# Both sets of small stores of the maximum put ahead of the last three first-layer weight loads in the DMA queue

## The chip, the cores and the metric

The kernel runs on the 8 cores of one Trainium2 chip. Each core takes 4 of the 32 batch rows and does the whole decoder layer for them; the cores don't talk to each other. The time is that of the device in microseconds (us), and it is the time of the slowest core. The kernel before has a median of 288.13 us over 3 runs (287.73 to 289.01).

## The reference, cut to what matters

The input x is (32, 128, 512) in 32-bit floats. Three sub-layers follow each other, each on a layer norm of x and added to it:

```python
x = x + attn(layernorm(x), W_in, b_in, W_out, b_out, gamma, beta)   # gated by cosine similarity of K and V
x = x + xattn(layernorm(x), ctx_512, ctx_512)                       # softmax attention, 32 query heads, 8 key heads, 16 wide
x = x + ffn(layernorm(x), W_r, b_r, W1, b1, W2, b2, A1, B1, A2, B2) # top 2 of 8 experts as low-rank adapters, D 512, F 2048
```

The change touches two things of it. The cross attention is

```python
scores = einsum('bkgsd,bktd->bkgst', qh, kh) / sqrt(16)
attn = softmax(scores, axis=-1)
out = einsum('bkgst,bktd->bkgsd', attn, vh)
```

and the feed-forward part begins with `base1 = x @ W1.T + b1`, whose weights W1 (512 x 2048) are the "first-layer weights".

## The kernel before, in words

A core works its 4 batch rows as two groups of two (g = 0 and 1; b is the row in a group). The stages of the two groups are interleaved: while group 0 is in its attention, group 1 is still in its projections. Every engine has one program written out in a fixed order and runs it strictly in that order; semaphores join the engines. All bulk transfers and the small stores go through one queue, that of SyncE (SPq), also in fixed order: a wait in it holds back everything that stands behind it.

Weights arrive as 32-bit pieces in staging places, and each is split into two 16-bit halves: ScalarE makes the high half (`high_weights`, line 698; the row names `w<-hs` when the piece is one of W1), and VectorE the low half (`low_weights`, line 936), or GpSimd for two of the pieces (line 540). A piece can be loaded only when the halves of the piece that had its place before are made. There are 21 pieces. W_OUT is 8. Piece 12 holds B1, and pieces 13 to 16 hold W1, 512 rows in four pieces of 128 x 2048 (1 MB each). The last three of them are W_OUT + 6, 7 and 8, that is pieces 14, 15 and 16. Pieces 14 and 16 use the same place, and 13 and 15 share the other one, so the load of 15 waits for GpSimd's low half of 13, and the load of 16 for VectorE's low half of 14. Pieces 17 to 20 are W2; their loads wait until group 1 has its x after the first sub-layer (`x1_rdy`).

The softmax needs the maximum of each query's scores ahead of the exponentials. For each batch row TensorE computes scores (line 1556), VectorE takes the maximum (line 1044, `negm`), TensorE turns it (line 1534), and VectorE splits it in two 16-bit parts (lines 1050 and 1051, `mT`). Four small DMAs of 4 KB each (`store_max`, line 460) write these parts into free rows of the queries, so that the second computation of the scores (`shifted_scores`, line 1571) has the maximum subtracted. The queries of batch row 0 of group 0 lie in a tile that the rows name KV, those of batch row 1 in ffn_scratch. ScalarE then takes the exponentials (line 775), casts every second one (line 783) and VectorE or GpSimd make the rest (lines 1060, 1062 and 607); TensorE multiplies with the values (lines 1594 to 1596).

ScalarE's order around this place is: high half of 14, high half of 15, exponential of heads 0, a product, exponential 1, and so on; the high half of 16 stands behind exponential 5. VectorE's order is: last maximum of batch row 1, its split, low half of 14, then the halves of the exponentials, with the low half of 15 behind n = 2 and that of 16 behind n = 10. TensorE turns the maximum of batch row 1 before its first shifted scores. GpSimd adds an output bias (line 564) for group 1 just before the low halves of the exponentials.

Of the kernel before, what the change touches and what calls it, by code (L numbers as in the profile page):

```python
# [98 lines left out]
def build(nc, x_d, keys_d, ctx_d, kconst_d, w_in_d, cols_d, b_kv_d, w_out_d, b_out_d,  # L99
          a1r_d, b_r_d, w1t_d, w2t_d, b2_d, b1t_d, a2t_d, b2t_d, rope_d, kd_d, out_d):  # L100
    ctx = ExitStack()
    with ctx:
# [296 lines left out]
        W_OUT = 2 * KC  # L399
# [6 lines left out]
        def staged(i, rows=P):  # L406

            shape = pieces[i][1]
            place, first, _ = stages[slot_of[i]]
            v = places[place][0:rows, first:first + int(np.prod(shape))]  # L410
            return v.rearrange("p (a n) -> p a n", a=shape[0]) if len(shape) == 2 else v
# [5 lines left out]
        def split_before(i):  # L417

            place, first, n = stages[slot_of[i]]
            return max((j + 1 for j in range(i) for q, f, m in [stages[slot_of[j]]]  # L420
                        if q == place and f < first + n and first < f + m), default=0)

        def wait_split(eng, n):

            by_pool = sum(i < n for i in POOL_PIECES)
            if n > by_pool:
                eng.wait_ge(s_lo, n - by_pool)
            if by_pool:
                eng.wait_ge(s_lo_p, by_pool)
# [5 lines left out]
        @block.sync  # L435
        def _(sp):
            def load_piece(i):
                if i >= BEFORE_W2:

                    sp.wait_ge(x1_rdy.sem, x1_rdy.count(NG - 1))  # L440
                if split_before(i):

                    wait_split(sp, split_before(i))
                for (r0, r1), src in pieces[i][0]:
                    sp.dma_start(staged(i)[r0:r1], src).then_inc(s_stage[slot_of[i]], 16)

            def spread_keys(g):

                for a in range(2):
                    for i, part in enumerate((0, 0, 1)):  # L450
                        at = a * SLOT + i * DH
                        sp.dma_start(kx[at:at + DH, :, :, a, :],
                                     kd_d[part, g * GB:(g + 1) * GB].rearrange("b (g d) t -> d b g t", d=DH)).then_inc(kx_in.sem, 16)

            def store_max(g, b):
                sp.wait_ge(mT_rdy.sem, mT_rdy.count(g, b + 1))
                for a in range(2):
                    for i in range(2):
                        at = a * SLOT + 3 * DH + i
                        sp.dma_start(QxT[g][b][at:at + 1, :, :], mT[a * PAIRS:(a + 1) * PAIRS, b, i, :]).then_inc(mT_in[b].sem, 16)  # L460

            sp.dma_start(cols[:, :], cols_d).then_inc(s_cols, 16)
            sp.dma_start(X[:, 0, :, :], x_d[0:GB].rearrange("b s d -> s b d")).then_inc(x_in[0], 16)
            for i in range(KC):
                load_piece(i)
                if i == 1:
                    sp.dma_start(X[:, 1, :, :], x_d[GB:2 * GB].rearrange("b s d -> s b d")).then_inc(x_in[1], 16)
            sp.dma_start(bkv[:, :], b_kv_d.partition_broadcast(P)).then_inc(s_bkv, 16)
            for i in range(KC, W_OUT):
                load_piece(i)  # L470
            sp.dma_start(rope[:, :, :], rope_d).then_inc(s_rope, 16)
            load_piece(W_OUT)
            sp.dma_start(keys[:, :, :], keys_d.rearrange("b n t -> n b t")).then_inc(s_kc, 16)
            sp.dma_start(bout[:, :], b_out_d.partition_broadcast(P)).then_inc(s_rows, 16)
            sp.dma_start(b2b[:, :], b2_d.partition_broadcast(P)).then_inc(s_rows, 16)
            sp.dma_start(brb[:, :], b_r_d.partition_broadcast(P)).then_inc(s_rows, 16)
            for i in range(W_OUT + 1, W_OUT + 6):
                load_piece(i)

            sp.wait_ge(s_khi, 1)  # L480
            sp.wait_ge(s_klo, 1)
            sp.dma_start(kd_d.rearrange("a b n t -> n a b t"), khl[:, :, :, :]).then_inc(s_kd, 16)
            sp.dma_start(vst[:, :, :], ctx_d[0:GB].rearrange("b t n -> t b n")).then_inc(v_in.sem, 16)

            sp.wait_ge(s_pconst, N_PCONST)
            for a in range(2):
                at = a * SLOT + 3 * DH
                sp.dma_start(kx[at:at + DH, :, :, a, :], kconst_d).then_inc(s_kconst, 16)

            sp.wait_ge(s_kd, 16)  # L490
            spread_keys(0)
            load_piece(W_OUT + 6)
            store_max(0, 0)
            load_piece(W_OUT + 7)
            store_max(0, 1)
            load_piece(W_OUT + 8)

            sp.wait_ge(v_lo.sem, v_lo.count(0))
            sp.dma_start(vst[:, :, :], ctx_d[GB:2 * GB].rearrange("b t n -> t b n")).then_inc(v_in.sem, 16)

            sp.wait_ge(st_ps.sem, st_ps.count(0))
            spread_keys(1)
            for i in range(BEFORE_W2, n_pieces):
                load_piece(i)
            for b in range(GB):
                store_max(1, b)
            for g in range(NG):
                for b in range(GB):
                    sp.wait_ge(out_rdy.sem, out_rdy.count(g, b + 1))
                    sp.dma_start(out_d[g * GB + b], OUT[:, b, :]).then_inc(out_st.sem, 16)  # L510

            sp.wait_ge(out_st.sem, out_st.count(NG - 1))
# [1436 lines left out]
```

## Time and profile before

| | us |
|---|---|
| median of 3 runs | 288.13 |
| the profiled execution | 287.05 |
| its span, slowest core (1) | 285.1 |
| spans of the 8 cores | 276.1 to 285.1 |
| TensorE matmul busy | 225.2 (79%) |
| VectorE busy | 216.0 (76%) |
| ScalarE busy | 150.3 (53%) |
| GpSimd busy | 111.7 (39%) |
| DMA queue 1, share of 16 engines | 24.3% |

The span runs from the first to the last instruction of a core. No engine is busy all the time; the engines hand work to each other, and where one of them waits, the others soon wait too. So the chain of waits tells more than the shares. Times in the rows are counted from the start of the span.

### The profile page before, as it was taken

What the parts mean: (1) busy time and instruction counts of PE and PEld (TensorE: products, weight loads), DVE (VectorE), ACT (ScalarE), POOL (GpSimd) and SP (SyncE); (2) the same over time, 40 slices, a digit from 0 to 9 for tenths busy, and PEclk for the clock granted to TensorE, in tenths of its full rate; (3) what the DMA queues carried; (4) which work ended last, traced back from release to release, by engine and by line L of the source; (5) the groups of instructions that cost most, each with busy time, mean ns of one, the idle gap of its engine ahead of it and who ended that gap; (6) DMA issues with size and microseconds to landing.
All of it is one profiled execution on the core that took longest, in us unless ns stands there. A gap on an engine that the chain in (4) does not pass through costs nothing.

```text
span 285.1 us, 5561 instructions; the slowest of 8 cores (276.1 to 285.1 us)
## 1 busy us (share of the span) xinstructions
PE 225.2 (79%) x2070; PEld 152.5 (53%) x2070; DVE 216.0 (76%) x416; ACT 150.3 (53%) x294; POOL 111.7 (39%) x130
## 2 busy tenths in 40 slices
PE   7674996797644496889678986969779979999993
PEld 7633563255512254378567763536535756777751
DVE  2779897789989999786799989787973656544463
ACT  2682863858548762135977655557500445444440
POOL 1695398289997343120212123354610012111120
PEclk9995989799955557799999998899959999999997
DMA  6998319750034002059022000000000100000002
GB/s 180 321 317 215 60 17 244 168 146 2 16 135 168 0 2 55 2 136 277 33 68 81 4 1 6 0 0 2 3 11 28 38 0 3 2 0 2 0 0 76
DMA packets 15722, 20.12 MB, mean 71 GB/s; under 512 B 8784, under 2 KB 9808, under 8 KB 15056
## 3 DMA queue, kind: packets, MB, share of 16 engines
q1 hardware_dynamic: 15696, 19.77, 24.3%
q8 instruction: 17, 0.28, 0.4%
q14 instruction: 9, 0.07, 0.1%
HBM read 18.38 MB, written 1.31 MB: 69 GB/s over the span
## 4 chain that ended last, share of the span: by engine, by line
PE 34%; DVE 28%; issue 12%; ACT 8%; POOL 7%; DMA 6%; SPq 2%; DVEq 1%; ACTq 0%; POOLq 0%
PE bank L1681 12%; PE bank L1638 7%; DMA region_b<-in_w_in 4%; PE bank L1503 3%; DVE negm L1044 3%; DMA hs<-in_w1t 2%; POOL ffn_scratch L619 2%; PE bank L1452 2%; DVE OUT L958 2%; DVE w L936 2%; DVE ffn_scratch L1164 2%; DVE ffn_scratch L1158 2%; DVE ffn_scratch L1062 2%; DVE KV L1060 1%; PE bank L1417 1%
## 5 line engine op out<-in xcount | busy, mean ns | idle before, releaser
L619 POOL TENSOR_TENSOR ffn_scratch<-ffn_scratch 128x256 f16<-128x256 f32 x32 | 23.5, 734 | 97.5 <-ACT ffn_scratch L807 97.5
L800 ACT ACTIVATE OUT<-bank,cols 128x256 f32<-128x256 f32 x64 | 29.9, 469 | 42.1 <-PE bank L1644 24.4
L1681 PE MATMUL bank<-w_in_and_w_out_then_w,hs 128*128 128x512 f16 x192 | 50.9, 401 | 0.7 <-DVE w_in_and_w_out_then_w L936 0.7
L1638 PE MATMUL bank<-xnT_then_h3T,w 128*128 128x256 f16 x384 | 46.5, 273 | 0.1
L1638 PEld LDWEIGHTS bank<-xnT_then_h3T,w 128*128 128x128 f16 x384 | 37.3, 98 | 6.8 <-issue 0.3
L1168 DVE TENSOR_TENSOR hs<-ffn_scratch,hs 128x256 f16<-128x256 f32 x32 | 20.9, 653 | 25.8 <-ACT hs L809 25.7
L1681 PEld LDWEIGHTS bank<-w_in_and_w_out_then_w,hs 128*128 128x128 f16 x192 | 18.3, 103 | 17.8 <-issue 4.2
L1044 DVE TENSOR_REDUCE negm<-bank 128x4 f32<-128x512 f32 x32 | 20.7, 682 | 0.5 <-PE bank L1556 0.4
L1643 PE MATMUL bank<-zT,lb1h 128*128 128x256 f16 x64 | 16.5, 273 | 2.1 <-ACT OUT L800 1.5
L936 DVE SCALAR_TENSOR_TENSOR w_in_and_w_out_then_w<-region_b,w_in_and_w_out_then_w 128x1024 f16<-128x1024 f32 (+2 forms) x13 | 16.4, 1269 | 1.0 <-ACT w_in_and_w_out_then_w L698 1.0
L1644 PE MATMUL bank<-zT,lb1l 128*128 128x256 f16 x64 | 16.5, 273 | 0.0
L607 POOL TENSOR_TENSOR ffn_scratch<-QA,KV 128x512 f16<-128x512 f32 x8 | 12.6, 1581 | 8.9 <-ACT KV L783 8.8
L1158 DVE TENSOR_TENSOR ffn_scratch<-OUT,rhoB 128x256 f32<-128x256 f32 x32 | 13.2, 413 | 3.1 <-ACT OUT L800 3.1
L607 POOL TENSOR_TENSOR qas<-EX,qas 128x512 f16<-128x512 f32 x8 | 10.4, 1294 | 11.9 <-ACT qas L783 11.9
L807 ACT ACTIVATE ffn_scratch<-ffn_scratch 128x256 f16<-128x256 f32 x32 | 13.1, 409 | 3.6 <-DVE ffn_scratch L1158 3.6
L1164 DVE SCALAR_TENSOR_TENSOR ffn_scratch<-OUT,ffn_scratch 128x256 f32<-128x256 f32 x32 | 13.6, 425 | 1.1
L775 ACT ACTIVATE EX<-bank,lnsa 128x512 f32<-128x512 f32 x16 | 10.8, 690 | 6.1 <-PE bank L1571 6.0
L1658 PE MATMUL bank<-a,ffn_scratch 128*128 128x128 f16 x64 | 10.0, 224 | 4.8 <-POOL ffn_scratch L619 4.8
L775 ACT ACTIVATE QA<-bank,lnsa 128x512 f32<-128x512 f32 x16 | 10.6, 694 | 6.0 <-PE bank L1571 6.0
L787 ACT ACTIVATE xnT_then_h3T<-bank 128x512 f16<-128x512 f32 x4 | 2.4, 597 | 21.4 <-PE bank L1417 21.4
L698 ACT ACTIVATE w_in_and_w_out_then_w<-region_b 128x2048 f16<-128x2048 f32 (+2 forms) x9 | 12.8, 1428 | 0.9 <-DMA region_b<-in_w_in 0.9
L1411 PE MATMUL bank<-idb 128*128 128x128 f16 x166 | 11.6, 238 | 2.0 <-POOL idb L524 2.0
(231 smaller groups left out, 599.1 us busy)
## 6 DMA issues: line engine op xcount, KB each, us to landing
hs<-in_w1t SPq DMA_DIRECT2D x4, 1024.0 KB, 7.0
region_b<-in_w2t SPq DMA_DIRECT2D x4, 1024.0 KB, 9.1
X<-in_x SPq DMA_DIRECT2D x2, 512.0 KB, 6.6
hs<-in_w_in SPq DMA_DIRECT2D x2, 512.0 KB, 6.5
region_b<-in_w_in SPq DMA_DIRECT2D x2, 512.0 KB, 10.4
region_b<-in_w_out SPq DMA_DIRECT2D x1, 1024.0 KB, 15.6
region_b<-in_b1t SPq DMA_DIRECT2D x2, 512.0 KB, 6.1
out_x<-OUT SPq DMA_DIRECT2D x4, 256.0 KB, 2.7
```

Of the source, the lines that this page charges most:

```text
L607: pool.tensor_tensor(exl[i], ex[i], exh[i], ALU.subtract).then_inc(ex_lo_p.sem, 1)
L619: pool.tensor_tensor(t2s[:, s, 1, :], T2[:, s, :], t2s[:, s, 0, :], ALU.subtract).then_inc(t2_lo.sem, 1)
L775: act.activation(ex[n % RING], AB[1 + u % 2][:, :], ACT.Exp, scale=SCORE_SCALE / (SQ * SQ), bias=lnsa[:, :]).then_inc(ex_rdy.sem, 1)
L800: act.activation(out[:, c % 2, :], HB[g][c][:, 0:T], ACT.Gelu_apprx_tanh, bias=b1c[:, c:c + 1], scale=1.0 / (SX * SW)).then_inc(done.sem, 1)
L936: low = dve.scalar_tensor_tensor(lo[:, cs], staged(i, rows)[:, cs], scale, hi[0:rows, cs], ALU.mult, ALU.subtract)
L1044: dve.tensor_reduce(negm[:, b, :, 2 * u:2 * u + 2].rearrange("p a q -> p q a"), AB[3 + u % 2][:, :].rearrange("p (q a t) -> p q a t", q=2, ...
L1158: dve.tensor_tensor(T2[:, s, :], H2[:, s, :], rhoB[:, :], ALU.mult).then_inc(t2_rdy.sem, 1)
L1164: dve.scalar_tensor_tensor(HS[:, s, :], H1[:, s, :], SH, T2[:, s, :], ALU.mult, ALU.add).then_inc(hs_rdy.sem, 1)
L1168: dve.tensor_tensor(hs[:, 1, c, :], HS[:, c % 2, :], hs[:, 0, c, :], ALU.subtract).then_inc(hs_lo.sem, 1)
L1638: mm(HB[g][c][:, 0:T], w1[:, wp, k, cs], h3T[:, xp, k, :], start=(k == 0 and (xp, wp) == PASSES[0]), stop=False, skip_group_check=True)
L1643: mm(HB[g][c][:, 0:T], lb1h[:, cs], zT[:, k, :], start=False, stop=False, skip_group_check=True)
L1681: mm(bank[:, :], hs[:, xp, c, b * S:(b + 1) * S], w2[:, wp, c, :], start=(c == 0 and (xp, wp) == PASSES[0]), stop=False, skip_group_check= ...
```

## The change

In the function of the SyncE queue, in group 0, the two calls that store the maximum stood between the last three loads of the first-layer weights. Now both stand in front of them:

```diff
             sp.wait_ge(s_kd, 16)
             spread_keys(0)
-            load_piece(W_OUT + 6)
             store_max(0, 0)
-            load_piece(W_OUT + 7)
             store_max(0, 1)
-            load_piece(W_OUT + 8)
+            for i in range(W_OUT + 6, W_OUT + 9):
+                load_piece(i)
```

Each `store_max` begins with a wait for the split maximum of its batch row. The waits that `load_piece` makes are the same as before. On SyncE's queue, from the spreading of the keys (kx) to the second spreading, before (`hs<-in_w1t` is a load of a first-layer piece, `KV<-mT` and `ffn_scratch<-mT` the small stores of batch rows 0 and 1):

```order
L452 DMA kx<-keys_split 16x16x128 x6
L445 DMA hs<-in_w1t 128x2048
L460 DMA KV<-mT 1x16x128 x4
L445 DMA hs<-in_w1t 128x2048
L460 DMA ffn_scratch<-mT 1x16x128 x4
L445 DMA hs<-in_w1t 128x2048
L499 DMA vst<-in_ctx 128x2x128
L452 DMA kx<-keys_split 16x16x128 x6
```

And the same stretch of the queue now:

```order
L452 DMA kx<-keys_split 16x16x128 x6
L460 DMA KV<-mT 1x16x128 x4
L460 DMA ffn_scratch<-mT 1x16x128 x4
L445 DMA hs<-in_w1t 128x2048 x3
L498 DMA vst<-in_ctx 128x2x128
L452 DMA kx<-keys_split 16x16x128 x6
```

The three loads moved behind the eight stores, and so behind both waits for the maximum. No other engine's order differs.

## Rows read from the trace of the kernel before

**Rows 1.** Span and mean granted TensorE clock of three cores.
```profile
core 0: 284.4 us, clock 0.894
core 1: 285.1 us, clock 0.888
...
core 5: 284.8 us, clock 0.895
```

**Rows 2.** Chain that ended last, core 1: start us, us, what.
```profile
75.57 6.46 DMA hs<-in_w1t
...
83.87 0.67 ACT EX L775
...
85.76 1.11 DVE qas L1060
```

**Rows 3.** SyncE's queue, core 1: start us, us, line, transfer.
```profile
55.71 0.44 SPq L445 DMA_DIRECT2D hs<-in_w1t  x1
73.03 2.44 SPq L460 DMA_DIRECT2D KV<-mT  x4
75.57 0.51 SPq L445 DMA_DIRECT2D hs<-in_w1t  x1
82.77 2.36 SPq L460 DMA_DIRECT2D ffn_scratch<-mT  x4
85.48 0.33 SPq L445 DMA_DIRECT2D hs<-in_w1t  x1
...
121.91 23.86 SPq L445 DMA_DIRECT2D region_b<-in_w2t  x4
```

**Rows 4.** Timeline of ScalarE, core 1, the high halves of pieces 14 to 16.
```profile
73.43 1.91 ACT L698 ACTIVATE w<-hs 128x2048 f16<-128x2048 f32 x1
82.06 1.91 ACT L698 ACTIVATE w<-hs 128x2048 f16<-128x2048 f32 x1 [6.71 <-DMA hs<-in_w1t]
...
91.92 1.90 ACT L698 ACTIVATE w<-hs 128x2048 f16<-128x2048 f32 x1
```

**Rows 5.** Timeline of VectorE, core 1, around the split maximum of batch row 1.
```profile
82.47 0.28 DVE L1051 SCALAR_TENSOR_TENSOR mT<-bank,mT 32x128 f16<-32x128 f32 x1
82.67 2.78 DVE L936 SCALAR_TENSOR_TENSOR w<-hs,w 128x2048 f16<-128x2048 f32 x1
...
95.12 0.42 DVE L1060 CAST qas<-EX 128x512 f16<-128x512 f32 x1
```

**Rows 6.** Timeline of GpSimd, core 1.
```profile
70.79 4.08 POOL L540 TENSOR_TENSOR w<-hs,w 128x2048 f16<-128x2048 f32 x1
...
82.04 4.54 POOL L564 TENSOR_TENSOR X<-X,bout 128x512 f32<-128x512 f32 x2
```

**Rows 7.** Landing (last number, us) of second-layer pieces: core 0 first three, core 1 last two.
```profile
region_b<-in_w2t SPq DMA_DIRECT2D x1, 1024.0 KB, 5.4
region_b<-in_w2t SPq DMA_DIRECT2D x3, 1024.0 KB, 8.8
region_b<-in_w2t SPq DMA_DIRECT2D x1, 1024.0 KB, 12.3
...
region_b<-in_w2t SPq DMA_DIRECT2D x1, 1024.0 KB, 7.9
region_b<-in_w2t SPq DMA_DIRECT2D x3, 1024.0 KB, 10.4
```

**Rows 8.** Timelines of SyncE's queue, ScalarE and VectorE on core 5.
```profile
82.91 2.36 SPq L460 DMA_DIRECT2D ffn_scratch<-mT  x4
...
82.71 0.69 ACT L775 ACTIVATE EX<-bank,lnsa 128x512 f32<-128x512 f32 x1
...
85.51 1.48 DVE L1060 CAST qas<-EX 128x512 f16<-128x512 f32 x1
```

**Rows 9.** Stretches, core 1: length; busy PE, PEld, DVE, ACT, POOL; clock; DMA share, GB/s.
```profile
82.00:107.00 25.00, 14.53 (x178) 8.20 (x177) 24.09 (x28) 19.70 (x33) 15.37 (x10) 0.50 0.14 49
107.00:121.00 14.00, 10.22 (x96) 5.82 (x94) 11.34 (x26) 2.67 (x5) 3.28 (x6) 0.72 0.13 29
```

## The prediction, made before the changed kernel was run

> **What bounds the kernel now.** I read the spans of the cores first, then the chain that ended last, then the timelines of SyncE's queue, ScalarE, VectorE and GpSimd around the moved stores, and last the DMA issues. The cores [rows 1] show several within 1 us of each other, at 284.4 to 285.1 us, so that any of these could end last; the time is that of the slowest, core 1. On core 1 the chain [rows 2] runs straight through the place of the change: from 75.57 to 82.03 us it is the landing of a first-layer weight piece (in_w1t, 1 MB), and at 83.87 us, after ScalarE's conversion of that piece, the first exponential of the first group (line 775). So the engines of the attention stage wait here for a DMA.
>
> The queue [rows 3] says why that DMA is late. I call the last three first-layer pieces 14, 15 and 16, as the program counts them. Piece 14 leaves at 55.71 us. The queue then stands in the wait for the maximum of batch row 0 until 73.03, issues its four stores (2.44 us), and only then issues piece 15, at 75.57. It stands again for batch row 1 until 82.77, issues four stores (2.36 us), and sends piece 16 at 85.48. ScalarE [rows 4] takes piece 14 at 73.43 with no wait, then idles 6.71 us until piece 15 has landed, converts it at 82.06, and comes to the exponentials. It takes piece 16 at 91.92, again with no wait.
>
> **The change part by part.** No instruction is added or removed; the order on every engine but the queue is the same. Three things change.
>
> (a) Piece 14 moves from 55.71 to behind both sets of stores. The second set waits for the maximum of batch row 1, which VectorE finishes at 82.47 + 0.28 = 82.75 us [rows 5]. Nothing on the way to that maximum needs piece 14 or 15: in VectorE's order the low halves of both come behind it (line 936 at 82.67 is the low half of 14), GpSimd makes no halves of these two, and ScalarE's work for the maximum's stage lies ahead of piece 14. So the stores start at 82.77 as before. They end at 85.13; between the last store and a load the queue took 75.57 - 73.03 - 2.44 = 0.10 us before, so piece 14 is issued at 85.23 instead of 55.71.
>
> (b) Piece 15 follows at once, at about 85.7 instead of 75.57. Its own condition, that GpSimd has finished with the piece that stood in its place, is met at 70.79 + 4.08 = 74.87 [rows 6].
>
> (c) Piece 16 still waits for VectorE's low half of piece 14, which now waits for ScalarE's high half, which waits for the landing.
>
> What is queued behind: ScalarE must convert 14 and then 15 before its first exponential. TensorE has two shifted scores done and waits for the exponentials; VectorE sits in front of the low half of 14; GpSimd runs out of work after the two bias additions of line 564. All four resume only when both pieces are in. Before, 14 had long landed when it was wanted and only 15 was waited for.
>
> The price is the landing of two 1 MB pieces issued together. The trace of before has no such pair, but it has three second-layer pieces (in_w2t, also 1 MB each) issued together [rows 7], by window of issue. On core 0 the first lands 5.4 us after its issue, and the three have a median of 8.8, which is that of the middle one. On core 1 it is 7.9 and 10.4. The middle one is issued half a microsecond behind the first, so the second piece is in 9.3 us (core 0) or 10.9 us (core 1) after the first's issue. The lower bound is that both land as if each were alone: 5.4 + 0.5 = 5.9 us. The upper bound is that the second lands as the third of three on core 0, 12.3 + 1.0 = 13.3 us. I take the middle of the two measured pairs, 10.1 us, since core 1 needed 6.46 us even for the single piece [rows 2].
>
> The Trainium skill ("DMA: Bandwidth & Descriptors", section "Anatomy of one DMA — SWDGE (gpsimd) path") fits one DMA, on GpSimd's path, as about 2.0 us fixed plus its bytes at 436 GB/s. For 2 MB in a row that is an estimate of 6.8 us, and by it the time would be about 3 us lower than by the rows. This trace does not follow it: it gives 4.4 us for 1 MB, and the single piece of [rows 2] took 6.46.
>
> Sum on core 1: issue 85.23 + landing 10.1 = 95.3. The conversion of 14 (1.91 us) lies within the landing of 15. The conversion of 15 to the first exponential was 83.87 - 82.06 = 1.81 us, so the exponentials start at 97.1 instead of 83.87: 13.3 us later.
>
> From this something is given back. Before, the start of the exponentials was hampered by leftovers: VectorE's low half of 14 ran until 85.45 and GpSimd's bias additions from 82.04 to 86.58 [rows 5, 6]. A cast of the same shape took 1.11 us at 85.76 [rows 2] and 0.42 us at 95.12. Now all of this is done during the wait: the low half of 14 needs 2.78 us after ScalarE's high half and is over at about 95.3. That returns 0.7 us on core 1. On core 5 [rows 8] VectorE was behind by more: exponential at 82.71, first cast only at 85.51 and 1.48 us long, where core 1 has 1.89 us from the one to the other. That is 0.9 + 1.1 = 2.0 us back. Core 5 by the same sum with core 0's pair: 82.91 + 2.36 + 0.10 + 9.3 = 94.7 landed, plus 1.8 for the conversion gives 96.5, 13.8 us later, 11.8 net, a span of 296.6. Core 1: 13.3 - 0.7 = 12.6 net, a span of 285.1 + 12.6 = 297.7. Core 1 stays the slowest.
>
> Everything behind hangs on the exponentials: the second set of keys waits for the last shifted score, and the second-layer loads at 121.91 [rows 3] wait for the second group's x1, not for a clock time. So the shift is carried to the end. The profiled execution took 287.05 us, 1.95 more than its span; 297.7 + 1.95 is 299.7. The median of before is 288.13, 1.1 above that execution, which gives 300.7 us, +4.4%.
>
> What the moves save: the small stores queue behind no bulk data in either order, since in both the load ahead of them has landed (piece 14 before batch row 0, piece 15 at 82.03 before batch row 1). The first set is issued at 73.03 in both kernels. So zero is saved there, and TensorE could not use it, as it begins the shifted scores only after the maximum of batch row 1.
>
> **The rivals.**
>
> Rival A, the landings overlap fully (the 5.9 us bound). ScalarE then is the limit: 5.4 + 1.9 + 1.9 = 9.2 us after 85.23 is 94.4, 10.6 us late, and with up to 2.0 back 8.6 net: 296.7 us. For it speaks that the queue's first piece on core 0 took 5.4 us; against it, that the middle ones took 8.8 and 10.4.
>
> Rival B, piece 16 becomes late too. It is issued when the low half of 14 is made: 85.23 + 5.4 + 1.91 + 2.78 = 95.3 (or 97.8 with core 1's landing of 7.9 us). ScalarE wants it 91.92 - 83.87 = 8.05 us after the first exponential, at 105.2. It has 7.4 to 9.9 us to land; the piece issued alone took 6.46 [rows 2], one of 7.9 would be just late, and one of 10.4 would cost up to 3 us. With landings as slow as the upper bound the sum reaches 304.5 us.
>
> Rival C, on the other side: the wait is paid back in the exponential stage. From 82 to 121 us VectorE is busy 24.09 + 11.34 = 35.4 of 39 us and ScalarE 19.70 + 2.67 = 22.4 [rows 9]. If the leftovers that are cleared during the wait were what made the stage so long, it would become bound by ScalarE and shrink by 39 - 22.4 = 16.6 us, against 13.3 us of wait: 284.8 us. It decides from the point where the stage gives back over 13 us. Against it: the leftovers are one low half of 2.8 us and two slowed operations, VectorE's remaining work is over 30 us in the same order, and TensorE is already at its 1.2 GHz level there (granted 0.50).
>
> Rival D, the order does not bind: ScalarE would be fed from elsewhere, or the stores would go first and find the maximum ready. The queue rows exclude it nearly: the wait before 82.77 is for a value that exists only at 82.75. It would give 288 us.
>
> **How the numbers follow.** My forecast has 0.70 (298.5 to 302.5 us as its own range), A with partial overlap 0.14, B 0.13, C 0.01, D 0.02. Left out below 297 and above 304 are some 0.15 together, so the range is 297.0 to 304.0. About 0.5% is what a measurement of this kernel can tell from no change. Faster has C's 0.01, no change 0.02, slower 0.97.
>
> **What would show it.** In the profile of the changed kernel: the queue has both sets of stores first and three in_w1t loads behind them, the first about 2.5 us after the maximum of batch row 1; ScalarE idles at line 698 twice, 16 to 19 us for piece 14 (from about 75 to 91-93) and 1 to 3 us for 15; the first exponential stands 10 to 11 us after the first of these loads is issued plus the conversion, near 97; VectorE's first cast of the exponentials takes 0.4 instead of 1.1 to 1.5 us; the line 698 of piece 16 shows no wait; the second-layer loads are issued near 134. It is wrong if the first exponential comes before 93, if the stage from the first exponential to those loads (38.0 us on core 1) shrinks by more than 3 us, or if a wait appears before piece 16.

## The result: 12 us slower, and the profile after

| | before | changed |
|---|---|---|
| median, us | 288.13 (5 runs, 286.04 to 289.30) | 299.49 (5 runs, 297.51 to 307.49) |
| ratio | | 1.0417, 95% interval 1.0376 to 1.0458 |
| profiled execution, us | 287.05 | 297.51 |
| its spans by core, us | 276.1 to 285.1 | 286.0 to 295.3 |

The kernel is 4.2% slower, 12.0 us by the ratio (10.8 to 13.2). The prediction was 300.7 us. Some executions of either kernel take several per cent longer while cores show a lower granted clock (307.49 us is one, and the ratio leaves such ones out), and in the profiled execution of the changed kernel cores 2 and 3 show such a clock (0.834 and 0.829 against 0.901 on core 5), so stages of single cores are compared below and not whole spans.

Lines of the changed kernel are numbered one lower behind the edit. The queue of SyncE on core 0, the slowest (start us, us, line, transfer), answers to [rows 3]:

```profile
73.54 2.49 SPq L460 DMA_DIRECT2D KV<-mT  x4
83.28 2.40 SPq L460 DMA_DIRECT2D ffn_scratch<-mT  x4
85.73 10.46 SPq L445 DMA_DIRECT2D hs<-in_w1t  x3
...
133.20 1.50 SPq L445 DMA_DIRECT2D region_b<-in_w2t  x3
```

The three loads of first-layer pieces stand behind both sets of stores. The 10.46 us of the third row are not one long issue: pieces 14 and 15 leave at once and 16 waits for VectorE's low half of 14, as it did before. The timeline of ScalarE on the same core answers to [rows 4]; the bracket is the idle time ahead of the instruction and what ended it:

```profile
91.60 1.91 ACT L697 ACTIVATE w<-hs 128x2048 f16<-128x2048 f32 x1 [17.69 <-DMA hs<-in_w1t]
93.99 1.91 ACT L697 ACTIVATE w<-hs 128x2048 f16<-128x2048 f32 x1 [0.48 <-DMA hs<-in_w1t]
95.81 0.67 ACT L774 ACTIVATE EX<-bank,lnsa 128x512 f32<-128x512 f32 x1
...
103.25 1.90 ACT L697 ACTIVATE w<-hs 128x2048 f16<-128x2048 f32 x1
```

ScalarE now waits 17.69 us for piece 14, where it had waited for 14 not at all, and for 15 between 5.2 and 6.7 us. Piece 16, converted at 103.25, shows no wait. The first exponential comes 12.5 us after the second set of stores is issued; before it was 0.2 us ahead of that issue on core 0 and 1.1 us behind it on core 1. That the others stand still too is seen in the waits of core 0 between 70 and 135 us (who waited for whom: us in all, times, longest):

```profile
POOL qas L606 <- ACT qas L782: 18.9, 3, 13.2
ACT w L697 <- DMA hs<-in_w1t: 18.2, 2, 17.7
...
PE bank L1570 <- ACT EX L774: 16.5, 3, 13.1
...
DVE w L935 <- ACT w L697: 10.3, 1, 10.3
```

The landing of these pieces is at the end of all four: ScalarE waits for it, and GpSimd, TensorE and VectorE for ScalarE, 10 to 13 us each in one piece. The chain of waits of core 0 (start us, us, what) passes through it:

```profile
85.73 0.58 SPq L445
86.40 7.57 DMA hs<-in_w1t
...
95.81 0.67 ACT EX L774
...
97.70 0.44 DVE qas L1059
```

The chain takes the landing of the second piece, 15: it is in at 93.97 us, 8.2 us after the first one's issue. The first cast behind the exponentials takes 0.44 us where it took 1.11 us [rows 2] and 1.48 us [rows 8].

So three stages tell the case on every core: from the issue of the second set of stores to the first exponential (a negative number means that the exponential came first), from there to the second-layer loads, and from there to the end. Medians over the 8 cores of one profiled execution of each kernel, in us, with the range; the time ratio is against the kernel before, with its 95% interval:

| kernel | stores to exp | exp to W2 loads | loads to end | time ratio |
|---|---|---|---|---|
| before | 0.33 (-0.20 to 1.45) | 39.27 (38.04 to 39.77) | 162.3 | 1 |
| changed | 12.19 (11.79 to 14.28) | 37.41 (37.21 to 37.77) | 162.2 | 1.0417 (1.0376 to 1.0458) |
| e1_row0_first | 3.42 (2.28 to 5.61) | 37.35 | 162.6 | 1.0009 (0.9962 to 1.0056) |
| e2_one_behind | 10.09 (9.27 to 11.43) | 37.45 | 163.0 | 1.0309 (1.0250 to 1.0368) |
| e3_convert_later | -0.13 | 39.89 (39.61 to 41.67) | 162.9 | 1.0026 (0.9984 to 1.0068) |
| e4_before_later15 | -0.19 | 38.73 (37.49 to 39.61) | 162.4 | 0.9953 (0.9920 to 0.9986) |
| e5_both_first | -0.19 | 39.67 | 162.3 | 1.0016 (0.9969 to 1.0063) |
| e7_later15_bias | -0.19 | 40.27 | 162.6 | 1.0017 (0.9978 to 1.0055) |
| e8_bias_late | 13.05 | 38.44 (38.07 to 38.98) | 163.1 | 300.63 us, one run |
| e9_low14_late | 12.01 | 38.50 (38.49 to 39.17) | 162.6 | 300.62 us, one run |
| e10_later15_bias_end | -0.19 | 39.65 | 162.2 | 1.0013 (0.9981 to 1.0044) |
| e11_bias_end_only | 0.08 | 39.71 | 162.4 | 1.0016 (0.9988 to 1.0043) |

Between before and changed the first stage grows by 11.9 us, the second gives 1.9 back, and the rest of the kernel does not change: the shift is carried to the end. These stages make 10 us of the 12; where the others may come from is said under the sum.

### The profile page after: what moved, and what is told of

Same layout as the page of the kernel before. It is cut to its first block, busy times and chain, and to the rows that moved or that the text cites. A ratio compares the mean times of both kernels' runs of the same rounds, so it can differ in the third digit from the quotient of the medians.

```text
span 295.3 us, 5561 instructions; the slowest of 8 cores (286.0 to 295.3 us)
## 1 busy us (share of the span) xinstructions
PE 226.3 (77%) x2070; PEld 152.8 (52%) x2070; DVE 215.0 (73%) x416; ACT 150.3 (51%) x294; POOL 108.9 (37%) x130
## 4 chain that ended last, share of the span: by engine, by line
DVE 34%; PE 34%; issue 10%; ACT 9%; DMA 6%; POOL 3%; SPq 2%; DVEq 1%; ACTq 0%; POOLq 0%
PE bank L1680 11%; PE bank L1637 7%; DVE negm L1043 4%; DMA region_b<-in_w_in 4%; PE bank L1502 3%; DVE w_in_and_w_out_then_w L935 3%; DMA hs<-in_w1t 3%; PE bank L1451 2%; DVE ffn_scratch L1163 2%; DVE ffn_scratch L1157 2%; DVE OUT L957 2%; DVE w L935 2%; DVE ffn_scratch L1061 2%; DVE KV L1059 1%; DVE region_b L990 1%
## 5 line engine op out<-in xcount | busy, mean ns | idle before, releaser
L1637 PEld LDWEIGHTS bank<-xnT_then_h3T,w 128*128 128x128 f16 x384 | 37.3, 98 | 6.9 <-issue 0.3
L1570 PE MATMUL bank<-KV,kx 128*128 128x256 f16 x32 | 7.5, 339 | 13.6 <-ACT EX L774 13.6
L697 ACT ACTIVATE w<-hs 128x2048 f16<-128x2048 f32 x4 | 7.6, 1907 | 18.2 <-DMA hs<-in_w1t 18.2
L1157 DVE TENSOR_TENSOR ffn_scratch<-OUT,rhoB 128x256 f32<-128x256 f32 x32 | 13.2, 413 | 3.1 <-ACT OUT L799 3.1
L935 DVE SCALAR_TENSOR_TENSOR w<-hs,w 128x2048 f16<-128x2048 f32 x3 | 7.8, 2603 | 10.3 <-ACT w L697 10.3
```

The lines of the kernel that those rows point to most:

```text
L935: low = dve.scalar_tensor_tensor(lo[:, cs], staged(i, rows)[:, cs], scale, hi[0:rows, cs], ALU.mult, ALU.subtract)
L1157: dve.tensor_tensor(T2[:, s, :], H2[:, s, :], rhoB[:, :], ALU.mult).then_inc(t2_rdy.sem, 1)
L1637: mm(HB[g][c][:, 0:T], w1[:, wp, k, cs], h3T[:, xp, k, :], start=(k == 0 and (xp, wp) == PASSES[0]), stop=False, skip_group_check=True)
```

## The experiments

**Which wait costs.** The first two take the change in steps. e1 puts only the stores of batch row 0 ahead:

```diff
-            load_piece(W_OUT + 6)
             store_max(0, 0)
+            load_piece(W_OUT + 6)
             load_piece(W_OUT + 7)
             store_max(0, 1)
             load_piece(W_OUT + 8)
```

> Only the stores of batch row 0 stand ahead of pieces 14 and 15; the stores of batch row 1 stand between 15 and 16, as before. Theory (the price is the wait for the maximum of batch row 1, then the landing of a pair): pieces 14 and 15 leave at about 75.6 and 76.1 us on a late core, the second is in 8.2 us after the first's issue (what the changed kernel showed), the first exponential starts near 85.7 instead of 81.6 to 83.9, and 1 to 2 us come back because VectorE and GpSimd clear their leftovers: 1 to 3 us slower than before, about 290. Rival (it is the small stores ahead of the loads as such, or any load behind the first set, that costs): most of the 12 us, 298 to 300.

The time is that of before (1.0009). The two late cores, where the time is made, show why; this is the queue and then ScalarE on core 0 of this kernel:

```profile
74.25 1.05 SPq L445 DMA_DIRECT2D hs<-in_w1t  x2
81.47 2.42 SPq L460 DMA_DIRECT2D ffn_scratch<-mT  x4
...
80.03 1.91 ACT L698 ACTIVATE w<-hs 128x2048 f16<-128x2048 f32 x1 [7.94 <-DMA hs<-in_w1t]
82.43 1.91 ACT L698 ACTIVATE w<-hs 128x2048 f16<-128x2048 f32 x1 [0.48 <-DMA hs<-in_w1t]
84.24 0.67 ACT L775 ACTIVATE EX<-bank,lnsa 128x512 f32<-128x512 f32 x1
```

Even behind the first set of stores the pair is in by 82.4 us, 1 us after the second set is issued. The first exponential is 2.6 us later than on core 0 of before (84.24 against 81.60), and 2.2 us come back behind it (37.35 against 39.57 us to the second-layer loads). I had expected 1 to 3 us in all; the measurement leaves at most 1.6. Cores 4 and 7 lose more, with 5.61 us in the first stage, but they are not the late ones (spans of 280.8 and 281.8 us against 284.4 and 285.4). The rival, that any load behind the first set costs most of the 12 us, is out.

e2 leaves piece 14 where it was and puts only 15 behind both sets:

```diff
             load_piece(W_OUT + 6)
             store_max(0, 0)
-            load_piece(W_OUT + 7)
             store_max(0, 1)
+            load_piece(W_OUT + 7)
             load_piece(W_OUT + 8)
```

> Piece 14 stays ahead of both sets of stores, at 55.7 us; only piece 15 waits behind both. Theory: 15 leaves at 85.2 us, lands alone in 5.2 to 6.5, so the first exponential comes at 92.3 to 93.6: 9.7 to 11 us later on the late cores, and nearly no leftovers remain (2 us back): 8 to 9 us slower than before, 296 to 297. So the second piece of the pair costs only some 3 us of the change. Rival (each piece that is moved costs its own landing and conversion in a row, 8 us each): about 6 us slower, 294.

1.0309 is 8.9 us, within the 8 to 9 of the theory. The queue and ScalarE on core 0:

```profile
82.06 2.40 SPq L460 DMA_DIRECT2D ffn_scratch<-mT  x4
84.56 1.00 SPq L445 DMA_DIRECT2D hs<-in_w1t  x2
...
89.65 1.91 ACT L698 ACTIVATE w<-hs 128x2048 f16<-128x2048 f32 x1 [13.80 <-DMA hs<-in_w1t]
91.46 0.67 ACT L775 ACTIVATE EX<-bank,lnsa 128x512 f32<-128x512 f32 x1
```

The piece lands in 5.1 us here. The expectation had it landing alone, but it does not: the condition of piece 16, the low half of 14, is long met in this version, and the second row shows that 15 and 16 leave together (x2 in 1.00 us). So 15 is the first of a pair here, as 14 is in the changed kernel. One piece behind the second wait makes 8.9 of the 12.0 us, and the second one the other 3.1, with some 2 us of uncertainty on that difference; by the stages of the profiles the second one adds 1.8 us (47.9 against 49.7 from the second stores to the second-layer loads).

**Is it the late landing, or who waits for it?** e3 keeps the queue of the changed kernel and moves the conversions behind the exponentials:

```diff
 # ScalarE
-            high_weights(W_OUT + 6)
-            high_weights(W_OUT + 7)
             for n in range(GB * KVH):
                 exps(0, *divmod(n, KVH))
...
-                if n == 5:
+                if n == 5:
+                    high_weights(W_OUT + 6)
+                if n == 9:
+                    high_weights(W_OUT + 7)
+                if n == 13:
                     high_weights(W_OUT + 8)
 # VectorE: low_weights of W_OUT + 6, 7, 8 from before n = 0, n = 2, n = 10 to n = 6, 10, 15
```

> The queue of the changed kernel, with both sets of stores first, but the halves of pieces 14, 15 and 16 are made later: ScalarE makes the high halves behind exponentials 5, 9 and 13, VectorE the low halves behind n = 6, 10 and 15. Theory (the loads are late without harm; the 12 us come from the conversions that stand ahead of the exponentials in ScalarE's fixed order): the first exponential starts right after the shifted scores, near 82.5 us, and the time is that of before or up to 2 us less, 286 to 288. Rival (late landing itself hurts, by the first-layer weights being late for the hidden layer at 128 us or by transfers beside the stage): 292 or more.

The time is that of before (1.0026, at most 0.7% over it), with the very queue that had cost 4.2%. ScalarE on core 5, and behind the dots one row of core 2:

```profile
81.95 0.69 ACT L775 ACTIVATE EX<-bank,lnsa 128x512 f32<-128x512 f32 x1 [9.23 <-PE bank L1573]
...
89.63 1.91 ACT L698 ACTIVATE w<-hs 128x2048 f16<-128x2048 f32 x1
...
90.82 1.91 ACT L698 ACTIVATE w<-hs 128x2048 f16<-128x2048 f32 x1 [1.44 <-DMA hs<-in_w1t]
```

The first exponential waits for the scores and no DMA, and the conversion of 14 has its data at 89.63 without a wait. It is so on five cores. On three the conversion still waits for its piece, 0.29, 1.44 and 1.60 us on cores 1, 2 and 7, and the second stage of the last two is the longest (41.5 and 41.7 us): behind exponential 5 the load is only just in time. What the loads themselves cost is then small; the 12 us were paid because two conversions stood ahead of the first exponential in an order that cannot be passed by.

**The stores against bulk data.** e5 puts both loads ahead of both sets of stores:

```diff
             load_piece(W_OUT + 6)
-            store_max(0, 0)
             load_piece(W_OUT + 7)
+            store_max(0, 0)
             store_max(0, 1)
             load_piece(W_OUT + 8)
```

> Both pieces 14 and 15 stand ahead of both sets of stores, 16 behind. Piece 15 leaves when GpSimd is done with 13, near 75 us on a late core, and the stores of batch row 0 follow 1 to 2 us later than before. Theory (the small stores of batch row 0 are wanted only after the maximum of batch row 1, so neither order of them against the loads is worth anything): the first exponential starts 0.2 us ahead of the second stores as on most cores before, time 288, within 0.5% of before. Rival (the place of the stores against bulk data matters): over 1.5 us either way.

No change can be measured (1.0016). On core 0 of this version, the queue and then VectorE:

```profile
75.25 0.36 SPq L445 DMA_DIRECT2D hs<-in_w1t  x1
75.65 2.48 SPq L460 DMA_DIRECT2D KV<-mT  x4
...
73.03 0.28 DVE L1051 SCALAR_TENSOR_TENSOR mT<-bank,mT 32x128 f16<-32x128 f32 x1
```

The maximum of batch row 0 is split at 73.31 us, and its stores leave 2.3 us later, behind the load of 15; in the kernel before they leave at once (72.06, after a split that ends at 72.03). The first exponential is 0.19 us ahead of the second set in both. So the two microseconds are not felt, and early stores of batch row 0 gain nothing that these runs can tell, which is the other half of why the change could not win.

**What gave back 2 us.** e8 and e9 put one leftover each back beside the exponentials of the changed kernel:

```diff
 # e8, GpSimd
+            pool.wait_ge(ex_rdy.sem, ex_rdy.count(0, 1))
             add_bout(1, 0)
             add_bout(1, 1)
 # e9, VectorE
             split_max(0, 1)
+            dve.wait_ge(ex_rdy.sem, ex_rdy.count(0, 1))
             low_weights(W_OUT + 6)
```

> The changed kernel, but GpSimd's bias additions wait for the first exponential, so that they again lie beside VectorE's first casts as in the kernel before. Theory (part of the 2.2 us given back was this contention): the time from first exponential to the second-layer loads rises from 37.4 to 38.5 to 39.5 us on all cores, first cast 1.1 to 1.5 us instead of 0.43. Rival (the give-back is VectorE's low half of 14 alone): stays at 37.4 to 37.6.

> The changed kernel, but VectorE's low half of piece 14 waits for the first exponential, so that its 2.3 to 2.8 us lie between this and the first cast again. Theory: the first cast comes 2.9 to 3.5 us after the start of the first exponential instead of 1.9, and the time to the second-layer loads rises by 0.5 to 1.5 us from 37.4; piece 16 leaves some 1 to 2 us later and is still in time. Rival (the stage is bound elsewhere): stays at 37.4 to 37.6.

e8 lengthens the second stage by 1.0 us in the median (38.44 against 37.41), e9 by 1.1. Together they account for the 2 us, about one each, by one profile of each. In e9 the low half puts the first cast 2.9 us behind the first exponential, and there it lies beside GpSimd's low exponential and takes 1.37 us. In e8 the first cast stayed at 0.43 us, against my expectation, although the additions ran from 98.04 to 100.73 beside it; what slowed was the next operation of VectorE. GpSimd and VectorE on core 5 of e8:

```profile
98.04 2.69 POOL L563 TENSOR_TENSOR X<-X,bout 128x512 f32<-128x512 f32 x2 [15.60 <-ACT EX L775]
...
99.18 0.43 DVE L1060 CAST qas<-EX 128x512 f16<-128x512 f32 x1 [2.35 <-ACT EX L775]
99.65 1.63 DVE L1062 TENSOR_TENSOR qas<-EX,qas 128x512 f16<-128x512 f32 x1
```

It took 1.63 us where the same operation took 0.69 at 98.16 us in the changed kernel. That one was not slowed either by the GpSimd operation that began 0.1 us behind it, but the next was. On core 0 of the changed kernel:

```profile
98.16 0.69 DVE L1061 TENSOR_TENSOR qas<-EX,qas 128x512 f16<-128x512 f32 x1
98.26 1.60 POOL L606 TENSOR_TENSOR qas<-EX,qas 128x512 f16<-128x512 f32 x1 [13.22 <-ACT qas L782]
98.77 1.64 DVE L990 SCALAR_TENSOR_TENSOR region_b<-region_b,wn 128x512 f16<-128x512 f32 x1
```

The operation of line 990 took 0.74 us at 88.35 on core 1 of before, when GpSimd was idle.

**A version ahead of both.** e4 has the queue of before and only moves the conversions: ScalarE makes the high half of 15 behind exponential 3 and that of 16 behind 9, VectorE the low halves of 14, 15 and 16 behind n = 2, 6 and 12.

```diff
 # ScalarE
             high_weights(W_OUT + 6)
-            high_weights(W_OUT + 7)
...
-                if n == 5:
+                if n == 3:
+                    high_weights(W_OUT + 7)
+                if n == 9:
                     high_weights(W_OUT + 8)
```

> The queue of the kernel before, with the high half of piece 15 behind exponential 3 and that of 16 behind exponential 9 on ScalarE, and VectorE's low halves of 14, 15, 16 behind n = 2, 6 and 12. Theory: in the kernel before ScalarE already waits 5 to 7 us for piece 15 (idle from 75.3 to 82.06 on core 1), of which up to 1.8 us delays the first exponential; VectorE's low half of 14 (2.8 us) delays the first cast. Taking both out of the way gives 1 to 2 us: 286 to 287. Rival (VectorE is the bound of the stage and the same work is only moved): no change, 288.

0.9953 (0.9920 to 0.9986): some 1.4 us faster than before (0.4 to 2.3), within the expected 1 to 2. It is the only version here that is measurably ahead, and by little: one of ten versions, with an interval that ends 0.14% from no change. Its first exponential waits for the scores on all cores (0.19 us ahead of the second set's issue everywhere). The second stage is not alike on them: 37.5 us on cores 2, 4 and 6, where the first cast takes 0.43 us, and 38.7 to 39.6 on the others, where it takes 1.3.

Three tries to gain on the GpSimd additions as well failed. e7 is e4 with `add_bout(1, 0)` and `add_bout(1, 1)` behind GpSimd's low exponentials of n = 4 and 8; e10 is e4 with both behind the last low exponential; e11 is the kernel before with the latter alone.

> The kernel with the high half of 15 behind exponential 3 (low halves behind n = 2, 6, 12), and in addition GpSimd adds the output bias of group 1 behind its low exponentials of n = 4 and 8 instead of ahead of all. Theory (the time from the first exponential to the second-layer loads is 37.4 us where GpSimd's bias additions do not lie beside VectorE's first casts and 38.8 to 39.6 where they do): all cores show first casts of 0.43 us; the stage is 37.4 us on all if the contention is gone, 38 to 39 if it only moved to n = 4 and 8. Time 286 to 287.5. Rival (the additions delay later exponentials on GpSimd): 288 or more.

> The halves of 15 and 16 made later as in the version that ran 0.5% ahead of before, and GpSimd's bias additions behind its last low exponential of the group, where it idled from 112.3 to 117.4 us. The version with the additions behind n = 4 and 8 had taken 40.3 us from the first exponential to the second-layer loads. Theory (the additions hurt wherever VectorE or the exponentials need the two engines, and not behind them): 37.4 to 38 us on all cores, 286 to 287 us, 0.3 to 1% ahead of before. Rival (in front of the last norm they delay it): over 38.5 us, no gain.

> The kernel before with only the bias additions moved behind the last low exponential of the group. Theory (two leftovers made the stage of before 39.5 instead of 37.4 us: VectorE's low half of 14 and these additions, about 1 us each): 38.3 to 38.7 us from the first exponential to the second-layer loads on the cores that had 39.5, first cast 0.43 instead of 1.48 us; 287 to 288 us. Rival (one of them is all of it): 37.4 or 39.5.

All three are level with the kernel before (1.0017, 1.0013, 1.0016), and e7 and e10 show nothing of what e4 had won. e7 and e10 missed both the time and the stage that I expected, and e11 the stage: 38.3 to 38.7 us, and it is 39.7. First casts are fast in all (0.41 to 0.43 us), but the second stage is 40.3, 39.7 and 39.7 us. Put anywhere in the stage, the additions meet VectorE. On core 0 of e10, GpSimd and then VectorE:

```profile
112.18 2.85 POOL L564 TENSOR_TENSOR X<-X,bout 128x512 f32<-128x512 f32 x2
...
112.42 1.49 DVE L1061 CAST KV<-QA 128x512 f16<-128x512 f32 x1
113.94 1.63 DVE L1063 TENSOR_TENSOR ffn_scratch<-QA,KV 128x512 f16<-128x512 f32 x1
```

and the same two operations on core 6 of e4, where GpSimd had made the additions from 84.18 to 86.67 us, ahead of the first cast at 86.63:

```profile
113.12 0.41 DVE L1061 CAST KV<-QA 128x512 f16<-128x512 f32 x1
113.56 0.69 DVE L1063 TENSOR_TENSOR ffn_scratch<-QA,KV 128x512 f16<-128x512 f32 x1
```

That is 2.0 us on VectorE, about what separates the two stages (39.75 and 37.49 us on these cores). GpSimd's gap at 112 us was idle time of GpSimd and not of VectorE.

## Why the prediction came out near

**The place and the mechanism** held: the stores leave at the same time relative to the maximum, the loads follow 2.45 us behind (2.46 predicted), the four engines stand still, piece 16 is in time. e1, e2 and e3 bear out that it is the wait for batch row 1's maximum together with the order of ScalarE.

**The landing of the pair** is the term that was mis-sized. I took 10.1 us from the first issue to the second landing, out of the second-layer loads of [rows 7]; on core 0 it was 8.2, and over the eight cores 7.5 to 10.1, with a median near 8, so on core 0 I was too high by 1.9. The estimate by the Trainium skill ("DMA: Bandwidth & Descriptors", section "Anatomy of one DMA — SWDGE (gpsimd) path"), 6.8 us for 2 MB by its fit for GpSimd's path, was too low by 1.4 there. The wait for piece 15 behind 14 was accordingly 0.5 to 1.1 us, and I had said 1 to 3. From the first load's issue to the first exponential it was 9.4 to 11.9 us, with a median of 9.8; the prediction had 11.9 for core 1 and 11.1 for core 5.

**What the landing depends on** was overlooked. Compare the four profiles in which such a pair leaves (changed, e1, e8, e9) by when the neighbouring core, 1 for 0, 3 for 2 and so on, issues its own pair; the time is from the first issue to the start of the conversion of the second piece:

| neighbour issues its pair | cores | second piece, us |
|---|---|---|
| over 4 us apart | 16 | 7.5 to 8.3 |
| within 2.3 us | 16 | 7.6 to 10.1 |
| of these, later than the neighbour by over 0.5 us | 6 | 8.9 to 10.1 |

Core 3 of the changed kernel issues 1.0 us after core 2 and needs 10.1 us; its first stage is the 14.28 us of the table. The single load of piece 15 in the kernel before shows the same: 5.0 us on core 0, and 6.5 on core 1, which issues 0.93 us later. The rows that I took the 10.1 us from are of that kind too, as cores 0 and 1 issue their second-layer loads 0.74 us apart (121.17 and 121.91), and they also have three loads in flight and not two. So 10.1 us is what a core pays whose neighbour has just started, and about 2 us too much for the others. No run sets the distance of two cores on purpose, and times are counted from each core's own start; so this is shown as a pattern of 32 cores, and not as a cause.

**What is given back** was stated as 0.7 us for core 1 and 2.0 for core 5. The second stage was to be 37.3 and 37.8 us by that, and it is 37.2 to 37.8 on all cores. The two causes are shown by e8 and e9, about 1 us each.

**The sum.** Stage by stage the cores lose 10.2 us in the median (39.5 to 49.7 us from the second stores to the second-layer loads), less than my 11.8 to 12.6, by the landing. The time lost 12.0 us. The time is made by the slowest core, and the first stage of the changed kernel spreads from 11.8 to 14.3 us where it had spread from -0.2 to 1.4 before. A core that is late for another reason and has a slow landing as well pays more than the median. The two other profiles with this queue show that: the slowest cores of e8 and e9, with spans of 298.6 and 298.5 us, are late ones whose neighbour issued 0.6 and 1.2 us ahead, and both have a first stage of 14.2 us. In the profiled execution of the changed kernel it did not happen (the slowest core has 12.5 us, and the time is 10.5 us over that of before), and the executions that make the median have no profile. So this is the likely source of the missing 1 to 2 us, but it is not shown. A term that was too large for most cores and this spread partly cancelled, and 300.7 came nearer to 299.49 than its parts deserve.

**The rivals.** A, that the landings overlap, was half right. The second piece is in 2.4 us after the first on core 0, not together with it; but converting the first takes 1.9 us of that, so ScalarE waits only 0.5 to 1.1 us more. A's 9.2 us from the first issue to the first exponential is nearer to the median of 9.8 than my 11.9, and its 8.6 us net misses the 10.2 of the stages by 1.6, as my 11.8 does. By the time, 296.7, it fell. B (piece 16 late) fell: no wait ahead of it on any core. C (the stage pays it back) fell: 2 us and not 13. D (the order does not bind) fell with the first row of the queue.

## What to carry to other kernels

In a queue that runs strictly in order, a small transfer that waits for a result holds back all bulk loads behind it, so the question is not how long the transfer takes but when its wait ends and which engine has the consumer of the next load ahead of critical work in its own order. Before moving something in such a queue, find that consumer; if the load cannot be early, the consumer can be late (e3 took the loss away, to within 0.7%, with the queue of the changed kernel, and e4 gained 0.5% on the kernel before). A wait of 12 us for the other engines does not cost 12 us when leftovers of theirs are done in it, and idle time of one engine is no free place for work that slows the engine beside it.

## What the runs showed of the hardware

- Beside a GpSimd tensor-tensor operation many of VectorE's casts of 128 x 512 take 1.1 to 1.5 us where they take 0.41 to 0.43 otherwise, and subtractions 1.5 to 1.6 us where they take 0.69. Not each one is slowed: the cast at 99.18 us in e8 and the subtraction at 98.16 in the changed kernel were not. I had seen the slow ones in the trace of before, but had not expected them to follow the additions to the places tried.
- Two loads of 1 MB issued 0.6 us apart are both in after 7.5 to 8.3 us when the neighbouring core issues its own over 4 us away, and after 8.9 to 10.1 us when it has issued them 0.6 to 2.3 us before (6 cores). One load of 1 MB took 5.0 us on core 0 of the kernel before, and 6.5 on core 1, which issued 0.93 us later.
